# Eight dense experts replaced by 23 blocks of rows sorted by expert in DRAM, with attention one tile deeper

### What does this kernel compute?

```python
x = x + cross_attention(layernorm(x), ctx, ctx)
x = x + self_attention(layernorm(x))
n = layernorm(x)
probs = softmax(n @ router_w.T + router_b)
weights, top1 = max(probs), argmax(probs)
y_all = einsum('bsd,eod->bseo', n, expert_w) + expert_b
x = x + take(y_all, top1) * weights
```

### What was edited?

The dense experts, their gates and the combination are taken out. Router and choice stay; for every tile TensorE counts with a triangular matrix how many earlier rows chose the same expert, VectorE turns that into a row index, and GpSimd writes the tile's rows (256 values, mean, scale, weight and row number) by an indirect DMA into a DRAM tensor that has room for 2048 rows for each expert. That tensor is filled with zeros during cross-attention, one chunk with each reload of the context. After the last tile VectorE works out which of the 23 blocks of 128 rows (15 + 8) belongs to which expert; SyncE loads each block from an address in a register, VectorE normalises it, TensorE turns it and multiplies it by the one expert, whose column comes from a register, VectorE adds it to the row, and GpSimd scatters it to the output by row number (rows of zeros have a number outside and are dropped). Attention is one tile deeper: projections of tile k+2, scores and softmax numerator of tile k+1, attention of tile k; probabilities are turned in a PSUM bank of their own, and the loop is written out step by step on every engine.

```diff
+RW = D + 4
+SLOTS = NG - 1 + E
+XS = 4
+OUTSIDE = 2 * B * LQ
+ZERO_CHUNKS = NG - 2
+ZERO_ROWS = 10
 
...
+        by_expert = nc.dram_tensor("rows_by_expert", [ZERO_CHUNKS * ZERO_ROWS * P, RW], F32, kind="Internal").ap()
...
+        zero_row, zeroed = keep("zero_row", [P, RW // 2]), kernel_ctx.enter_context(nc.semaphore("zeroed"))
...
+                zero_chunks = by_expert.rearrange("(n p r) (h w) -> n p (r h) w", p=P, r=ZERO_ROWS, h=2)
+
+                def clear_rows(n):
+                    sp.dma_start(zero_chunks[bass.ds(n, 1)].rearrange("o p r w -> (o p) r w"),
+                                 zero_row[:, :].unsqueeze(1).to_broadcast([P, 2 * ZERO_ROWS, RW // 2])).then_inc(zeroed, 16)
...
                 def reload_ctx(g):
                     sp.wait_ge(v_made, (g.n - 1) * G)
                     load_ctx(g)
+                    clear_rows(g.n - 2)
...
+                sp.wait_ge(zero_made, 1)
...
-        def steps(e, step):
-
-            peeled = lambda c: step(Tile(0, c, 2), *(0 <= c + d < NG for d in (2, 1, 0, -1, -2)))
-            for c in range(-2, 4):
-                peeled(c)
-            with e.Fori(0, (NG - 6) // 2) as i:
-                for c in (4, 5):
-                    step(Tile(i, c, 2), True, True, True, True, True)
-            for c in range(NG - 2, NG + 2):
-                peeled(c)
...
+        def steps(step):
+
+            for k in range(-3, NG + 3):
+                step(k, *(0 <= k + d < NG for d in (3, 2, 1, 0, -1, -2, -3)))
...
                 sp.dma_start(w_exp[:, :, :], a["w_exp"]).then_inc(e_in, 16)
-
-                def store(g, par):
-                    sp.wait_ge(e_taken, g * 4 + 4)
-                    sp.dma_start(out[:, bass.ds(g, 1), :].rearrange("p o d -> p (o d)"), acc[:, par, :]).then_inc(stored[par], 16)
-                with sp.Fori(0, NG // 2) as i:
-                    store(i * 2, 0)
-                    store(i * 2 + 1, 1)
-                sp.wait_ge(stored[0], NG // 2 * 16)
-                sp.wait_ge(stored[1], NG // 2 * 16)
+                sp.dma_start(b_exp[:, :], a["b_exp"].rearrange("e d -> (e d)").unsqueeze(0)).then_inc(e_in, 16)
+                sp.wait_ge(scattered, NG * 16)
+                sp.wait_ge(slots_made, 2)
+                for s in range(SLOTS):
+                    if s >= XS:
+                        sp.wait_ge(e_taken, s - XS + 1)
+                        sp.wait_ge(row_i_made, s - XS + 1)
+                    first = sp.value_load(first_i[0:1, s:s + 1], min_val=0, max_val=E * B * LQ)
+                    sp.dma_start(xs[:, s % XS, :], by_expert[bass.ds(first, P), :]).then_inc(xs_in[s % XS], 16)
...
+                def scatter(g):
+
+                    pool.wait_ge(placed, g + 1)
+                    if g == 0:
+                        pool.wait_ge(zeroed, ZERO_CHUNKS * 16)
+                        pool.wait_ge(tabled, 3)
+                    nc.gpsimd.indirect_dma_start(by_expert, bass.IndirectOffsetOnAxis(ap=place_i[:, g:g + 1], axis=0),
+                                                 rows[:, g, :], None).then_inc(scattered, 16)
+
+                def step(k, prepares, projects, scored, attends, leads, ends, leaves):
+                    if leaves:
+                        scatter(k - 3)
+                    if prepares:
+                        root_of_first(k + 3)
                     if attends:
                         residual_input(k)
-                    if prepares:
-                        root_of_first(k.plus(2))
                     if leads:
-                        root_of(k.plus(-1))
+                        root_of(k - 1)
                     if projects:
-                        block_diagonal(k.plus(1))
+                        block_diagonal(k + 2)
                     if attends:
                         gather_output(k, 0)
                         gather_output(k, 1)
-                steps(pool, step)
+                steps(step)
+
+                out_rows = out.rearrange("p g d -> (p g) d")
+                for s in range(SLOTS):
+                    pool.wait_ge(row_i_made, s + 1)
+                    pool.wait_ge(e_taken, s + 1)
+                    nc.gpsimd.indirect_dma_start(out_rows, bass.IndirectOffsetOnAxis(ap=row_i[:, s:s + 1], axis=0),
+                                                 ys[:, s % XS, :], None, bounds_check=B * LQ - 1, oob_is_err=False
+                                                 ).then_inc(stored[s % XS], 16)
+                for i in range(XS):
+                    pool.wait_ge(stored[i], len(range(i, SLOTS, XS)) * 16)
...
-                def experts(g, p):
-                    if g.c < 2:
-                        pe.wait_ge(e_in, 16)
-                    if not (g.c == 0 and p < 2):
-                        pe.wait_ge(e_taken, g.n * 4 + (p - 1))
-                    for c in range(NC):
-                        mm = nc.tensor.matmul(e_ps[:, p % 2, :], xt2[:, g.c % 2, c, :], w_exp[:, c, p * 512:(p + 1) * 512],
-                                              start=(c == 0), stop=(c == NC - 1))
-                    mm.then_inc(e_made, 1)
...
+                def count_earlier(g):
+
+                    pe.wait_ge(chosen_made, g + 1)
+                    if g == 0:
+                        pe.wait_ge(tabled, 3)
+                        pe.wait_ge(numbered, 5)
+                    pe.wait_ge(x2_made, min(g + 2, NG))
+                    nc.tensor.matmul(c_ps[:, D:D + E], before[:, :], chosen[:, g % 2, :], start=True, stop=False)
+                    nc.tensor.matmul(c_ps[:, D:D + E], ones[:, :], earlier[:, g % 2, :], start=False, stop=True).then_inc(ranked, 1)
+
+                def step(k, prepares, projects, scored, attends, leads, ends, leaves):
                     if projects:
-                        turn_first(nxt)
+                        turn_first(k + 2)
                     if ends:
-                        experts(done, 0)
-                    if leads:
-                        project_out(last)
-                    if ends:
-                        experts(done, 1)
+                        route(k - 2)
                     if projects:
-                        project_in(nxt)
-                    if ends:
-                        turn_gates(done, leads)
+                        project_in(k + 2)
                     if attends:
                         turn_probs(k)
-                    if ends:
-                        gate_biases(done)
-                        experts(done, 2)
+                    if leads:
+                        project_out(k - 1)
                     if attends:
                         attend(k, 0)
-                    if leads:
-                        turn_second(last)
-                    if ends:
-                        experts(done, 3)
+                    if scored:
+                        scores(k + 1)
                     if attends:
                         attend(k, 1)
                     if leads:
-                        route(last)
-                steps(pe, step)
+                        turn_second(k - 1)
+                    if ends:
+                        count_earlier(k - 2)
+                steps(step)
+
+                pe.wait_ge(chosen_made, NG + 1)
+                pe.wait_ge(placed, NG)
+                nc.tensor.matmul(c_ps[0:1, 0:E], ones[:, 0:1], earlier[:, NG % 2, :], start=True, stop=True).then_inc(counted, 1)
+
+                def turn_rows(s):
...
+                    if s >= 2:
+                        pe.wait_ge(kept3, s - 1)
+                    for c in range(NC):
+                        mm = nc.tensor.transpose(turned_ps[s % 2][:, c * P:(c + 1) * P], xn3[:, s % 2, c * P:(c + 1) * P], ident[:, :])
+                    mm.then_inc(turned3, 1)
+
+                def expert(s):
+                    at = pe.value_load(column_i[0:1, s:s + 1], min_val=0, max_val=(E - 1) * D)
+                    pe.wait_ge(kept3, s + 1)
+                    if s >= 2:
+                        pe.wait_ge(e_taken, s - 1)
+                    for c in range(NC):
+                        nc.tensor.matmul(expert_ps[s % 2][:, 0:D], xt3[:, s % 2, c, :], w_exp[:, c, bass.ds(at, D)], start=(c == 0), stop=False)
+                    nc.tensor.matmul(expert_ps[s % 2][:, 0:D], ones[0:1, :], b_exp[:, bass.ds(at, D)], start=False, stop=True
+                                     ).then_inc(e_made, 1)
+
+                pe.wait_ge(e_in, 32)
+                pe.wait_ge(slots_made, 2)
+                turn_rows(0)
+                for s in range(SLOTS):
+                    if s + 1 < SLOTS:
+                        turn_rows(s + 1)
+                    expert(s)
 
...
+                        act.wait_ge(p_turned, k + 1)
+                        nc.scalar.activation(p_t[:, k % 2].rearrange("p t n -> p (t n)"), t_ps[:, :], ACT.Copy).then_inc(p_kept, 1)
...
                         keep_output(k, 1)
+                    if scored:
+                        act.wait_ge(masked, k + 2)
```

(168 more changed lines are left out.)

322 lines of the change are left out of this document (150 added, 172 removed).

### What does the profiler show before the change?

One profiled execution on the slowest core, in us unless ns is written; L12 is line 12 of the kernel. 1 busy time (PEld: TensorE's weight loads), 2 busy tenths in 40 slices (PEclk: granted clock), 3 DMA queues, 4 the chain that ended last, 5 costly groups with the idle time before them and its releaser, 6 DMA issues. The chain is left out here.

```text
span 1057.1 us, 20547 instructions
## 1 busy us (share of the span) xinstructions
PE 935.7 (89%) x5473; PEld 652.4 (62%) x5473; DVE 840.9 (80%) x3352; ACT 634.3 (60%) x1931; POOL 315.3 (30%) x554
## 2 busy tenths in 40 slices
PE   4996799899889989889989876858899999999998
PEld 2564466667657766657666654537676666667664
DVE  4269999999999999989999996014677776776765
ACT  2574699789869989869988966514322322232220
POOL 0010123333323333223323212324443434344331
PEclk9998989899989999989999956757898998999899
DMA  5011100110110111011010100020000000000000
GB/s 204 12 40 40 41 31 13 42 42 2 41 45 1 42 42 42 2 44 42 2 41 1 43 2 2 1 82 1 1 11 6 5 5 10 5 5 10 6 6 16
DMA packets 8454, 27.22 MB, mean 26 GB/s; under 512 B 2253, under 2 KB 4823, under 8 KB 6167
## 3 DMA queue, kind: packets, MB, share of 16 engines
q1 hardware_dynamic: 6900, 24.75, 6.6%
q10 hardware_dynamic: 1442, 1.19, 0.3%
HBM read 23.58 MB, written 2.36 MB: 25 GB/s over the span
## 5 line engine op out<-in xcount | busy, mean ns | idle before, releaser
L749 DVE SCALAR_TENSOR_TENSOR junk_v<-sh_sb,tau 128x257 bf16<-128x257 f32 x512 | 231.3, 521 | 1.1
L397 POOL TENSOR_TENSOR om<-o_sb,quad_mask 128x256 f32<-128x256 f32 x64 | 42.4, 663 | 365.7 <-ACT o_sb L594 365.7
L1300 PE MATMUL e_ps<-w_exp,xt 128*128 128x512 f32 x256 | 141.9, 684 | 0.0
L468 PE MATMUL k_ps<-ctx_sb,wk 128*128 128x257 f32 x512 | 132.4, 401 | 10.4 <-issue 9.3
L478 PE MATMUL v_ps<-wv,ctx_sb 128*128 128x256 f32 x512 | 127.9, 395 | 0.0
L632 ACT ACTIVATE s_sb<-s_sb,neg 128x257 f32<-128x257 f32 x256 | 126.4, 500 | 0.0
L490 PE MATMUL s_ps<-k_t,q_bd 64*128 64x258 f32 x512 | 93.0, 441 | 35.3 <-ACT sh_sb L611 34.9
L468 PEld LDWEIGHTS k_ps<-ctx_sb,wk 128*128 128x128 f32 x512 | 93.8, 194 | 44.6 <-issue 33.7
L716 DVE MAX8 top<-s_sb 128x8 f32<-128x257 f32 x256 | 98.9, 413 | 24.5 <-ACT s_sb L609 22.0
L749 DVE SCALAR_TENSOR_TENSOR junk_v<-sh_sb,low 128x257 bf16<-128x257 f32 x256 | 114.6, 516 | 0.6
L478 PEld LDWEIGHTS v_ps<-wv,ctx_sb 128*128 128x128 f32 x512 | 96.5, 199 | 16.9 <-issue 4.0
(11 more groups left out here) (184 smaller groups left out, 1747.5 us busy)
## 6 DMA issues: line engine op xcount, KB each, us to landing
ctx_sb<-in_ctx_t SPq DMA_DIRECT2D x16, 1028.0 KB, 4.8
x_sb<-in_x SPq DMA_DIRECT2D x4, 512.0 KB, 6.4
w_exp<-in_w_exp SPq DMA_DIRECT2D x1, 2048.0 KB, 8.0
out_x<-acc SPq DMA_DIRECT2D x16, 128.0 KB, 1.7
ctx_sb<-in_w_qkv SPq DMA_DIRECT2D x1, 768.0 KB
wq<-in_wq ACTq DMA_DIRECT2D x1, 256.0 KB, 7.8
wv<-in_wv ACTq DMA_DIRECT2D x1, 256.0 KB
wo<-in_wo ACTq DMA_DIRECT2D x1, 256.0 KB
```

The source lines that it names most:

```text
L468: mm = nc.tensor.matmul(k_ps[:, m, 0:LK], wk[:, c, m * P:(m + 1) * P], ctx_sb[:, g.c % 2, b, c, :], start=(c == 0), stop=(c == NC - 1))
L749: newton.post(v.scalar_tensor_tensor(junk_v[:, r % JUNK, :], row, t[:, 0, r:r + 1], row, ALU.is_gt, ALU.mult, accum_out=total[:, 0, r:r + 1]))
L1300: mm = nc.tensor.matmul(e_ps[:, p % 2, :], xt2[:, g.c % 2, c, :], w_exp[:, c, p * 512:(p + 1) * 512], start=(c == 0), stop=(c == NC - 1))
```

### What were the times without the change?

| | us |
|---|---|
| time, median of 3 runs | 1058.61 |
| the profiled execution, span of its trace | 1057.1 |
| busy over the span: TensorE, VectorE, ScalarE, GpSimd | 935.7, 840.9, 634.3, 315.3 |

### What was expected?

TensorE was taken to bound the last 317 us, busy for 308.09. Savings of 106 us less 10, 15, 62 and 3 left about 16 us saved: 1042 us, range 1005 to 1080, with chances 0.63 faster, 0.10 same, 0.27 slower.

### What happened to the run time?

Run time went up by 3.9%.

The changed kernel takes 1099.94 us against 1058.25 us (medians of four runs each), a ratio of 1.0387 (95% interval 1.0366 to 1.0409): slower by 41.7 us, where 16 us less was forecast.

A forecast was written before the change was run, and what follows sets the result against it.

The forecast's parts named there:

- fill, tail and first load: Around the steps: one more step to fill and a longer tail cost about 10 us; numbering blocks and first load, about 15.
- the last store: At the kernel's end, after the last block: the final store to the output was taken to add 3 us.
- The step of 14 us: Last part, tile to tile: without experts TensorE needs about 12.5 us, VectorE 10.5 plus 3 of waits; 14 instead of 20.6.
- The block of 2.7 us: After the last tile: TensorE needs 2.0 us a block before the register's load, GpSimd's scatter 2.7; 23 blocks cost 62 us.
- pacing by GpSimd's scatter or by the register loads: In the blocks: either could set 4 us a block instead of 2.7, costing 30 us more and ending near 1072 us.
- The indirect DMAs: GpSimd's scatter in the blocks: without a profile row, it was assumed to take 2.7 us a block.
- The zeros that should hide: In cross-attention: clearing the DRAM rows should hide, as DMA is nearly idle there; no cost was counted.

### Why was the prediction wrong?

The prediction came to 1042 us: steps of 14 us instead of 20.6 save 106 us on 16 tiles, fill, tail and first load give back 25, 23 blocks of 2.7 us and the last store 65, and the zeros cost nothing. The change took 1099.9 us against 1058.3 us. The work left in a step and in a block was counted about rightly; its clock was not: two of the terms, the step and the block, rested on rows read where the granted clock was 0.92.

The main cause of the slowdown is the lower granted clock of TensorE in the new last part. It was 0.92 with the dense experts; after the change it was 0.74 in the steps and 0.50 in all the blocks. Two small edits that change this and nothing of the scheme gave back 31 us (ScalarE copies two results before its exponential) and 33 us (the bias product uses 128 rows instead of one). With both, and the zeros written half a tile later, the same scheme takes 1029.3 us, 0.9715 of the kernel before (0.9679 to 0.9751).

- *The step of 14 us.* It was worked out from rows read at a granted clock of 0.92, as if freed time on TensorE were simply saved. Measured: 17.0 us in the steady steps, 16.4 on average, so fifteen steps took 245.4 us where 210 were forecast. Each step has a place where TensorE waits some 1.8 us for ScalarE's copies, which stand behind the exponential; after it a part of the step runs at a granted clock of 0.50, sixteen products taking 3.78 us instead of 2.05 at 1.00. Filling this wait with unread products, and leaving all else, raised the clock to 0.87 and shortened the steps from 16.4 us on average to 14.8 and the kernel by 22 us, although it added work; so the clock, not the wait, is the larger loss. With the copies put first the clock is 0.85 and the step 14.4 us on average, about 15 in the steady ones: 30 of the 35 us came back, 25 of them as shorter busy time of nearly as many instructions.
- *The block of 2.7 us.* The terms were two transposes and three products, 2.0 us of TensorE by rows read at a granted clock of 0.92. (The row for a product gives the time of one instruction, and a product is two that overlap: 64 instructions for 32 products. The sum came near all the same, since at a granted clock of 1.00 TensorE is busy 35.36 us in 20 blocks, 1.8 each.) Measured: 3.47 us, TensorE alone, 18 us more in 23 blocks. The prediction named pacing by GpSimd's scatter or by the register loads as the danger; neither occurred: the scatter holds GpSimd for 0.99 us a block, and TensorE is recorded busy without a gap. The danger was a product with only one row of weights: with it the clock stayed at 0.50 for 76 us of recorded work without a gap. When ten products kept TensorE at work just before the blocks and brought the clock to 1.00, it fell back in the second block and stayed at 0.50. With 128 rows, and the same columns and order, it rose to 1.00 and the block took 2.1 us.
- *The indirect DMAs.* The prediction had no row for them. They land in a median of 2.5 us on the output and 2.7 us into the sorted rows.
- *The zeros that should hide.* Cross-attention ended 7.8 us later, at 705.1 instead of 697.3 us. With each chunk of zeros held back until the context load issued just before it had landed, it ended at 704.8 us; with each chunk half a tile later, at 693.7 us, and the kernel took 1087.6 us. The zeros lengthen a wait that TensorE has at each turn of its loop, from 4.6 to 6.1 plus 4.2 us at the first. A DMA share that is small on average, 0 to 2 tenths in each slice of cross-attention on the page of the kernel before, hid the moments at which the zeros stood in TensorE's way; that what they hold up is the loading of the loop's code is likely, not shown.
- *The rest.* Against the forecast, the steps saved 54.6 us and not 106, the stretch from the first block's load to the end took 88.4 us and not 65, and the zeros cost 7.8: 83 us worse. Fill, tail and first load, forecast at 25 us, cost nothing (4.7 us more ahead of the steps, 5.5 less behind them): 26 us better, some 7 of it because fifteen steps stand here against sixteen. Together that is the miss of 57 us in the traces' spans. Where the 26 us lie was not separated further.

The direction was wrong because the change was judged as a removal of TensorE work from a part bound by TensorE. What that work did for the clock had no term. That its long products had kept the clock up is argued: the runs show 0.92 with them, 0.74 without them, and 0.87 with the wait of each step filled.

### What carries over to other kernels?

When a change takes dense products away from TensorE, price what remains at a lower granted clock too, from rows read there (here sixteen products took 3.78 us at 0.50 and 2.05 at 1.00), and look for each wait that it leaves behind and for a product with one row of weights like the one here. A wait can cost more than its length: here the waits of the steps are 22.9 us in all, filling them with work gave back 22 us, and reordering the engine that ends them 31. Bulk transfers that seem free by the average DMA share should be placed away from loop turns: here that gave back 12 us.

### What did the runs show of the hardware?

- A bias product with one row of weights kept the granted clock at 0.50 in a stretch recorded as 76.00 us busy of 76.00; the same product with 128 rows (same columns and order) let it rise to 1.00 by the third block and stay there for the next 42 us, with TensorE busy 35.36 of them.
- Four unread products in a wait of some 1.8 us for another engine, once a step, raised the granted clock of the steps from 0.74 to 0.87 and shortened the kernel by 22 us.
- Ten products of 128x128 by 256 columns brought the clock from 0.50 to 1.00 in a stretch where TensorE had waited 7.3 us, and cost no time (1097.07 us beside 1099.9), but the level did not last beyond the second block.
- DMA writes of 1.3 MB in 520-byte pieces, 15.0 us each, lengthened TensorE's wait at the first turn of its loop from 4.6 us to 10.3 us in all, and at the second from 4.7 to 10.1, without any data dependence between them; written half a tile later, they left it at 4.5 and 4.9.
